# The rows of C spread over the partitions by DMA instead of by TensorE and ScalarE

### What is the reference?

```python
def step(h, inp):
    d_t, u_t, B_t, C_t = inp
    h = h * jnp.exp(d_t[..., None] * A) + (d_t * u_t)[..., None] * B_t[:, :, None, :]
    return (h, jnp.einsum('bkdn,bkn->bkd', h, C_t))

dbl = jnp.einsum('bkdl,kcd->bkcl', xs, x_proj_w)
dts, Bm, Cm = (dbl[:, :, :DR], dbl[:, :, DR:DR + N], dbl[:, :, DR + N:])
```

### What does the change do?

The projection is kept in three buffers `xps`. SyncE issues, for every step, a DMA that reads one row of C out of one partition of `xps` and writes it to all 128 partitions of a slot of `csb` (two DMAs, of 64 partitions each, in the last third of the steps). TensorE's matmuls for C and ScalarE's copies go, as do the parts of C: `hi`, `mid` and `lo` are made on 32 partitions and stacked by three DMAs a chunk instead of six. The picks of TensorE for the first two thirds are single columns of an identity read with a step of zero.

```diff
-        S = sb("S", [96, STEPS * 128], BF16)
+        S = sb("S", [96, NPICK], BF16)
...
-        partC = [take_area(HC, 96).bitcast(BF16) for _ in range(2)]
-        xps = take_area(CH)
+        xps = [take_area(CH) for _ in range(3)]
...
+        def spread(row, p):
+            return row.rearrange("o (x c) -> o x c", x=1).broadcast_to([1, p, CH])
+
+        def pick(s):
+            t, n = divmod(s, N)
+            if t == 2:
+                return S[:, 2 * N + 128 * n:2 * N + 128 * n + 128]
+            return S[:, t * N + n:t * N + n + 1].broadcast_to([96, 128])
...
-                    for k in range(PASS * l, PASS * l + PASS):
-                        sp.wait_ge(lo_ready.sem, lo_ready.at(img, k + 1))
+                    def stack_parts(k):
+                        sp.wait_ge(lo_ready.sem, lo_ready.at(img, first + k + 1))
                         for i, part in enumerate((hi, mid, lo)):
-                            for j, dst in enumerate((partB[k % 2], partC[k % 2])):
-                                parts_in.inc(sp.dma_start(dst[32 * i:32 * i + 32, :],
-                                                          part[32 * j:32 * j + 32, :]), by=16)
+                            parts_in.inc(sp.dma_start(partB[k % 2][32 * i:32 * i + 32, :], part[0:32, :]), by=16)
+
+                    stack_parts(0)
+                    for g in range(PASS * STEPS):
+                        k, s = divmod(g, STEPS)
+                        if g >= CRING:
+                            sp.wait_ge(g_ready.sem, g_ready.at(img, base + g - CRING + 1))
+                        row = 32 + (N if s // N == 1 else 0) + s % N
+                        if s // N < 2:
+                            c_in[g % CRING].inc(sp.dma_start(
+                                csb[:, g % CRING, :], spread(xps[k % 3][row:row + 1, :], 128)), by=16)
+                        else:
+                            for h in (0, 1):
+                                c_in[g % CRING].inc(sp.dma_start(
+                                    csb[64 * h:64 * h + 64, g % CRING, :],
+                                    spread(xps[k % 3][row + N * h:row + N * h + 1, :], 64)), by=16)
+                        if s == LO_AT + 3 and k + 1 < PASS:
+                            stack_parts(k + 1)
...
-                            c_banks(csb_ready, base + g + 1)
-                            for a, n in BANKS:
-                                last = pe.matmul(cps[:, a:a + n], pick, partC[k % 2][:, a:a + n], start=True,
-                                                 stop=True)
-                            c_ready.inc(last)
...
+                        if k >= 3 and j == 0:
+                            act.wait_ge(g_ready.sem, g_ready.at(img, (first + k - 2) * STEPS))
...
-                        act.wait_ge(c_ready.sem, c_ready.at(img, base + g + 1))
-                        if g >= CRING:
-                            act.wait_ge(g_ready.sem, g_ready.at(img, base + g - CRING + 1))
-                        csb_ready.inc(act.activation(csb[:, g % CRING, :], cps, ACT.Copy))
...
-                        pool.wait_ge(csb_ready.sem, csb_ready.at(img, base + g + 1))
+                        slot = c_in[g % CRING]
+                        pool.wait_ge(slot.sem, slot.at(img, l * (slot.per // 2) + c_incs(g)))
```

More of the change, by code:

```diff
@@ L48 @@
 YLAG = 4
+NPICK = 2 * N + N * 128
 BLK = L // 128
@@ L106, with c_incs @@
 NF = 2 * (HID + 3 * C)
+def c_incs(g):
+    return sum(32 if i % STEPS // N == 2 else 16 for i in range(g % CRING, g + 1, CRING))
 class Tick:
@@ L210, in program @@
         idle = sb("idle", [128, 24])
-        arena = sb("arena", [128, 32 * CH + CH // 2])
+        arena = sb("arena", [128, 33 * CH + CH // 2])
         def area(at, n, p=128):
@@ L320, in program @@
         lo_ready = tick("lo_ready", 12)
-        parts_in = tick("parts_stacked", 12 * 96)
+        parts_in = tick("parts_stacked", 12 * 48)
         dtp_ready = tick("dtproj_ready", 36)
@@ L332, in program @@
         b_ready = tick("B_broadcast", 12 * STEPS)
-        c_ready = tick("C_broadcast", 12 * STEPS)
-        csb_ready = tick("C_copied", 12 * STEPS)
+        c_in = [tick(f"C_in_slot_{i}", 2 * c_incs(PASS * STEPS - CRING + i)) for i in range(CRING)]
         decay_ready = tick("decay_ready", 12 * STEPS)
@@ L380, in _ @@
             sp.dma_start(Wt[:, :], w_in).then_inc(once, 16)
-            sp.dma_start(area(NF, STEPS * 128, 96), s_in).then_inc(once, 16)
+            sp.dma_start(area(NF, NPICK, 96), s_in).then_inc(once, 16)
             sp.dma_start(fw, f_in).then_inc(out_stored.sem, 16)
@@ L384, in _ @@
                 for l in (0, 1):
-                    for k in range(PASS * l, PASS * l + PASS):
-                        sp.wait_ge(lo_ready.sem, lo_ready.at(img, k + 1))
+                    first = PASS * l
+                    base = first * STEPS
+                    def stack_parts(k):
+                        sp.wait_ge(lo_ready.sem, lo_ready.at(img, first + k + 1))
                         for i, part in enumerate((hi, mid, lo)):
-                            for j, dst in enumerate((partB[k % 2], partC[k % 2])):
-                                parts_in.inc(sp.dma_start(dst[32 * i:32 * i + 32, :],
-                                                          part[32 * j:32 * j + 32, :]), by=16)
+                            parts_in.inc(sp.dma_start(partB[k % 2][32 * i:32 * i + 32, :], part[0:32, :]), by=16)
[15 more added lines that the diff above has]
+                            stack_parts(k + 1)
                     sp.wait_ge(y_out.sem, y_out.at(img, 18 * (l + 1)))
@@ L414, in products @@
                         pe.wait_ge(sem, value)
-                    pe.matmul(gps(name)[:, 0:2], S[:, 0:128], S[:, 0:2], start=True, stop=True)
+                    pe.matmul(gps(name)[:, 0:2], pick(0), S[:, 0:2], start=True, stop=True)
                 for a, n in PIECES:
@@ L494, in project_dt @@
                             last = pe.matmul(cps[:, a:a + n], w(lq + "dt", 2 * R, 64, 128 * t, 128),
-                                             xps[64:64 + 2 * R, a:a + n], start=True, stop=True)
+                                             xps[k % 3][64:64 + 2 * R, a:a + n], start=True, stop=True)
                         dtp_ready.inc(last)
@@ L505, in _ @@
                         if k < PASS:
-                            pick = S[:, 128 * s:128 * s + 128]
                             if s == 0:
-                                pe.wait_ge(parts_in.sem, parts_in.at(img, 96 * (first + k + 1)))
+                                pe.wait_ge(parts_in.sem, parts_in.at(img, 48 * (first + k + 1)))
                             if g >= 2:
@@ L511, in _ @@
                             for a, n in BANKS:
-                                last = pe.matmul(drive[g % 2][:, a:a + n], pick, partB[k % 2][:, a:a + n],
+                                last = pe.matmul(drive[g % 2][:, a:a + n], pick(s), partB[k % 2][:, a:a + n],
                                                  start=True, stop=True)
                             b_ready.inc(last)
-                            c_banks(csb_ready, base + g + 1)
-                            for a, n in BANKS:
-                                last = pe.matmul(cps[:, a:a + n], pick, partC[k % 2][:, a:a + n], start=True,
-                                                 stop=True)
-                            c_ready.inc(last)
                         r = g - YLAG
@@ L672, in copy_projection @@
                         act.wait_ge(xp_ready.sem, xp_ready.at(img, 4 * (first + k) + j + 1))
-                        xps_ready.inc(act.activation(xps[0:76, j * XQ:(j + 1) * XQ], cps[0:76, 0:XQ], ACT.Copy))
+                        if k >= 3 and j == 0:
+                            act.wait_ge(g_ready.sem, g_ready.at(img, (first + k - 2) * STEPS))
+                        xps_ready.inc(act.activation(xps[k % 3][0:76, j * XQ:(j + 1) * XQ], cps[0:76, 0:XQ], ACT.Copy))
                     def part_hi(k, _):
                         act.wait_ge(xps_ready.sem, xps_ready.at(img, 4 * (first + k) + 4))
-                        hi_ready.inc(act.activation(hi[0:64, :], xps[0:64, :], ACT.Copy))
+                        hi_ready.inc(act.activation(hi[0:32, :], xps[k % 3][0:32, :], ACT.Copy))
                     def part_mid(k, _):
                         act.wait_ge(res_ready.sem, res_ready.at(img, first + k + 1))
-                        mid_ready.inc(act.activation(mid[0:64, :], res[0:64, :], ACT.Copy))
+                        mid_ready.inc(act.activation(mid[0:32, :], res[0:32, :], ACT.Copy))
                     def copy_dt(k, t):
@@ L833, in _ @@
             last.then_inc(prepared, 1)
-            ve.tensor_copy(S[:, :], area(NF, STEPS * 128, 96))
+            ve.tensor_copy(S[:, :], area(NF, NPICK, 96))
             ve.tensor_copy(wq1[:, :], fw[0:C, 0:2 * HID], saturate=False)
@@ L1089, in part_res @@
                             pool.wait_ge(relu_ready.sem, relu_ready.at(img, 3 * (first + k)))
```

(8 more changed lines are left out.)

### Where does the old version spend its time?

One profiled execution on the slowest core, in us unless ns is written; L12 is line 12 of the kernel. 1 busy time (PEld: TensorE's weight loads), 2 busy tenths in 40 slices (PEclk: granted clock), 3 DMA queues, 4 the chain that ended last, 5 costly groups with the idle time before them and its releaser, 6 DMA issues. The chain is left out here.

```text
span 35904.9 us, 328469 instructions
## 1 busy us (share of the span) xinstructions
PE 27936.8 (78%) x93248; PEld 13058.9 (36%) x93248; DVE 30928.0 (86%) x25557; ACT 20246.3 (56%) x24196; POOL 20496.5 (57%) x11205
## 2 busy tenths in 40 slices
PE   7777777777777777777777777777777777777777
PEld 3333333333333333333333333333333333333333
DVE  8888988889888898888988889888888888898888
ACT  5555565555655556555565555655556555565555
POOL 6555665556655566555665556655566555665556
PEclk9888998889988899888998889988899888998889
DMA  0000000000000000000000000000000000000000
GB/s 10 3 5 3 4 4 3 5 3 4 4 3 5 3 4 4 3 5 3 4 4 3 5 3 4 4 3 5 3 4 4 3 5 3 4 3 3 5 3 4
DMA packets 101097, 131.75 MB, mean 4 GB/s; under 512 B 56624, under 2 KB 93488, under 8 KB 96944
## 3 DMA queue, kind: packets, MB, share of 16 engines
q1 hardware_dynamic: 95376, 95.65, 1.1%
q0 software_dynamic: 3840, 14.16, 0.2%
HBM read 20.08 MB, written 14.16 MB: 1 GB/s over the span
## 5 line engine op out<-in xcount | busy, mean ns | idle before, releaser
L1127 POOL TENSOR_TENSOR arena<-arena 128x768 f32<-128x768 f32 x9216 | 17456.8, 1894 | 8727.1 <-DVE arena L952 8473.5
L952 DVE TENSOR_TENSOR_SCAN arena<-arena,carry,ps 128x768 f32<-128x768 f32 x9216 | 16717.2, 1814 | 1070.0 <-DVE ps L944 369.8
L532 PE MATMUL ps<-arena,Wt 128*128 128x512 f32 (+1 forms) x36864 | 14121.0, 507 | 59.4 <-POOL arena L1127 38.2
L736 ACT ACTIVATE arena<-arena,A 128x768 f32<-128x768 f32 x9216 | 8599.0, 933 | 7914.4 <-DVE arena L952 7839.9
L944 DVE TENSOR_TENSOR ps<-arena,ps 128x768 f32<-128x768 f32 x9216 | 8743.6, 949 | 423.0 <-POOL arena L1112 228.6
L512 PE MATMUL ps<-arena,S 96*128 96x512 bf16 (+1 forms) x18432 | 4780.4, 342 | 5541.1 <-DVE arena L952 5508.1
L532 PEld LDWEIGHTS ps<-arena,Wt 128*128 128x128 f32 x36864 | 6572.9, 198 | 5978.9 <-issue 4877.1
L745 ACT ACTIVATE arena<-ps 128x768 f32<-128x768 f32 x9216 | 7457.2, 809 | 1484.2 <-PE ps L517 1435.5
L517 PE MATMUL ps<-arena,S 96*128 96x512 bf16 (+1 forms) x18432 | 4731.3, 340 | 539.0 <-ACT arena L687 423.6
L512 PEld LDWEIGHTS ps<-arena,S 96*128 96x128 bf16 x18432 | 1259.4, 100 | 8775.2 <-DVE arena L952 8231.2
L517 PEld LDWEIGHTS ps<-arena,S 96*128 96x128 bf16 x18432 | 1744.0, 100 | 2181.8 <-ACT arena L687 656.8
(11 more groups left out here) (125 smaller groups left out, 16577.3 us busy)
## 6 DMA issues: line engine op xcount, KB each, us to landing
arena<-arena SPq DMA_DIRECT2D x1152, 48.0 KB, 1.9
arena<-ys SPq DMA_DIRECT2D x32, 576.0 KB, 4.5
ys<-in_x POOLq DMA_DIRECT2D x16, 864.0 KB, 6.9
out<-ys SPq DMA_DIRECT2D x16, 864.0 KB, 6.2
Wt<-in_w SPq DMA_DIRECT2D x1, 2806.0 KB, 12.2
arena<-in_pick SPq DMA_DIRECT2D x1, 2304.0 KB, 23.2
arena<-in_f SPq DMA_DIRECT2D x1, 672.0 KB, 24.8
```

Source lines behind the costliest of these rows:

```text
L532: last = pe.matmul(yps[:, a:a + n], w("ident"), gbuf[:, r % GRING, a:a + n], start=(n_ == 0 and q == 0), stop=(n_ == N - 1), skip_group_ch ...
L736: decay_ready.inc(act.activation(decay[:, g % 2, :], delta[k % 2][:, t, :], ACT.Exp, scale=A[:, a:a + 1]))
L952: h_ready.inc(ve.tensor_tensor_scan(hbuf[:, g % RING, way], decay[:, g % 2, way], drive[g % 2][:, way], carry[:, s:s + 1], ALU.mult, ALU.add))
L1127: g_ready.inc(pool.tensor_tensor(gbuf[:, g % GRING, :], hbuf[:, g % RING, :], csb[:, g % CRING, :], ALU.mult))
```

### How fast was the old version?

| | |
|---|---|
| median of 3 runs | 35901.08 us (35894.97 to 35915.4) |
| span of the profiled execution | 35904.9 us |
| VectorE busy | 30928.0 us (86%) |
| TensorE matmuls busy | 27936.8 us (78%) |
| GpSimd busy | 20496.5 us (57%) |
| ScalarE busy | 20246.3 us (56%) |
| DMA packets | 101097, 131.75 MB, mean 4 GB/s |

### Faster or slower?

The kernel now needs 199.1% more time.

The changed kernel takes 107372.74 us (median of 4 runs, 107359.95 to 107378.24), the kernel before 35900.26 us on the same occasions (4 runs): 2.991 times as long, 95% interval 2.987 to 2.995.

The account below looks back on a forecast made before the run. Transfers out of one partition, not VectorE's 2.76 us a pass, were to bound the kernel: 6144 x 15.0 + 3072 x 13 = 132.1 ms, plus about 8 ms outside the scan, makes 140 ms. Forecast 138,000 us, between 95,000 and 155,000.

Parts of the forecast that it names:

- What the change removes lies in idle time of its engines and gives almost nothing: In the scan: ScalarE's copy of C (809 ns) and its TensorE share are off VectorE's path of 2.76 us a pass.
- Partitions share ways in groups: Reading side of each pass's transfer: all 128 copies leave by a single way, 393,216 B at 26.3 GB/s, 15.0 us.
- the move of 64 partitions to 64: Transfer in the earlier trace: 590 KB at 210 GB/s in all, taken as a sign that partitions share ways into memory.
- the number of eight ways: Estimate for the memory's ways: eight carry the 210 GB/s, 26 GB/s each.
- Four transfers are in flight, and neighbouring rows don't overlap: Scan's transfers of C: four in flight wouldn't overlap, as consecutive rows lie in neighbouring partitions; 6144 passes at 15.0 us.
- The last third, with two rows 16 partitions apart, overlaps only a little, 13 us a step: Last third of the scan: two rows read 16 partitions apart may overlap a little, 3072 passes at 13 us.
- About 8 ms outside the steps: Time outside the scan: 35.9 ms less 9216 passes of about 3.0 us, about 8 ms.
- the sum of 140 ms: Whole kernel: 132.1 ms for the passes and about 8 ms outside the scan; the forecast given was 138 ms.
- The strongest way to the other side: Scan's transfers: reading one row not limited, 1.3 us hidden behind VectorE, shorter prologues give 0.1 ms; 35,800 us; faster 0.09.

### Why was the prediction right, and where its sum was off?

The main cause of the slowdown is the reading side of the transfers: each step copies one row of 3072 bytes 128 times out of a single partition of SBUF, and four neighbouring partitions share a way of reading of about 27 GB/s. 393,216 bytes then take 14.5 us, against a step of VectorE of about 3 us. With the same packets and bytes read from all 128 partitions the kernel took 35652.81 us instead of 107372.74. With half of each row transferred, a step inside a group of four took 7.2 us, so the price is by the byte.

Point by point:

- *What the change removes lies in idle time of its engines and gives almost nothing.* Right. With C neither spread nor copied nor transferred the kernel took 35650.15 us, 0.7% less than before. Of that, VectorE's copies of the scan's ends account for about 0.15 ms (446 ns each before, 382 ns in this run, 2304 of them).
- *Partitions share ways in groups, inferred from the move of 64 partitions to 64 at 210 GB/s where the loads over 128 ran at 298; one row leaves by one way at 26.3 GB/s, 15.0 us.* The mechanism and the price held: 14.5 us, 27 GB/s. The inference was weaker than it looked: 210 is 70% of 298 and not half, the number of eight ways that turned 210 into 26.3 came from no row of the trace, and in that move the writing side spans 64 partitions as well. So by the rows alone the closeness of 15.0 us was in part luck; the run with all partitions read is what settled the side.
- *Four transfers are in flight, and neighbouring rows don't overlap.* Right only inside a group of four partitions. The last transfer of a group overlaps with the first of the next: in one chunk of the trace the steps of partitions 35, 39, 43 and 47 came after 10.3, 8.2, 4.9 and 7.2 us. (In the next group the short one, 6.8 us, is partition 49, just ahead of the small transfers for B, and partition 51 took 13.6 us.) So the first two thirds took 12.8 us a step, not 15.0: 6144 x 2.2 us = 13.5 ms of the miss, of which about 3 ms is the rate (14.5 against 15.0 us) and the rest this overlap. Nor are four in flight: SyncE's instruction that issues a transfer takes 13.0 us at the median and the transfer lands 42.3 us after its issue began, so there are about three, one of them still being issued.
- *The last third, with two rows 16 partitions apart, overlaps only a little, 13 us a step.* This is the step that failed; the 13 us had no row behind it. The two halves went side by side at 56 GB/s and a step took 7.05 us: 3072 x 5.95 us = 18.3 ms too much.
- *About 8 ms outside the steps.* 7.1 ms, as 107.4 ms less 6144 steps of 12.8 us and 3072 of 7.05 us.

So the mechanism was right and two terms of the sum were not: 13.5 + 18.3 + 0.9 = 32.7 ms is the distance of the sum of 140 ms from the measured 107.4. The strongest way to the other side, that reading one row isn't limited, would have given 35.8 ms; it describes the run in which the reads were spread over all partitions (35.65 ms).

The Trainium skill, "SBUF — State Buffer", section "Door 1: The DMA port swizzle (why `[64,N]` ≈ `[32,N]`)", puts partitions 0 to 3 and 32 to 35 on one port, the next four on another, and prices a port at 27.2 GB/s. By that figure a step would be 14.46 us, as an estimate. The trace agrees, with 14.5 us inside a group and a shorter step at the last partition of a group, 35, 39, 43 and 47; that partitions 32 apart share a port no run here shows.

### What carries over to other kernels?

A spread by DMA out of one partition costs all of its copies at the rate of that partition's way, although 16 DMA engines work on it: before it replaces work of a compute engine, divide the bytes written (not those of the row) by about 27 GB/s and compare with the time of a step. DMA engines that are 85% occupied at 35 GB/s in sum were here waiting at a shared way, and what cured it was to read other partitions, with queue and buffers as they were. And an engine's copies that lie in its idle time, here 7457.2 us of ScalarE and the picks of TensorE, are worth 0.7% when they go.

### What did the runs show of the hardware that was not expected?

- Transfers from different groups overlap, but with the rows of C taken in turn from four groups of partitions (73798.29 us) they ran at the rate of two ways (56 GB/s, 7.2 us a step), while transfers that each read 16 neighbouring partitions, four groups at once, had 98 GB/s (44373.5 us).
- SyncE can be held while it issues a transfer. The instruction took 0.465 us at the median when all partitions were read, 13.0 us with one row read 128 times, and 6.8 us with the rows in turn, where the transfer landed 22.5 us after its issue began: about two transfers handed over and a third being issued, which fits the rate of two ways. Four buffers did not give four transfers at once. What sets that number is open.
- Two transfers at once can double the rate. In the last third, where a step reads two rows from different groups, it was 56 GB/s instead of 27. The Trainium skill, "SBUF — State Buffer", section "Can I just issue two DMAs to hit both halves?", says that two DMAs at once, on tiles at partitions 0 and 64, gained only 6% over one. Here two one-row transfers on different groups doubled the rate, and for this kernel the measurement decides.
- A small transfer behind the large ones waits with them: the 48 KB moves of B's parts land after 10.1 us at the median instead of 1.9.
- 3.7 GB of transfers hardly touched the compute engines: with all partitions read, the scan takes 1814 ns as before and GpSimd's product 1903 ns against 1894 (1900 with no transfer of C). This agrees with the Trainium skill, "SBUF — State Buffer", whose section "Who interferes with whom" gives DMA ports of its own.
- TensorE's granted clock fell from 0.905 of the full 2.4 GHz on the mean to 0.582, near the lower level of 1.2 GHz, while its busy share fell from 78% to 37%, and its 128x512 matmuls in f32 went from 507 to 867 ns on the mean (40028.0 us busy against 27936.8 with a fifth fewer matmuls). This cost little: TensorE makes up 3% of the chain that ended last, the transfers 77%.
